# Token projections in split operands, a fourth bank for turned frames, and new orders on all engines

## The diff under test

Projection blocks 0 to 3 keep an early and a late part, the late part now in split operands; blocks 4 and 5 take all tokens at once. The turned, normalised tokens are kept split for all tokens, and the plain copy for the late ones is gone. Frames are turned through four banks in place of three. All pieces of W are asked for ahead of ScalarE's first work, the row vectors ahead of the columns, the gates and the QKV bias at other places. Two products of ones, which nothing reads, stand before the first frame products. The lists of all engines are put in another order.

```diff
+LATE_COLS = LATE_TOK + LATE_TOK % 2
...
-X_GROUP, X_BANKS, X_AT = 2, 3, 2 * P
+X_GROUP, X_BANKS, X_AT = 2, 4, 2 * P
 WQKV_PIECES = BLOCKS // 2
 PIECE = 2 * P
 A_BANKS, B_BANK = 3, 2
-ROPES = [(0, 2, True), (2, 4, True), (4, 5, True), (0, 4, False), (4, 5, False)]
+EARLY_PART, LATE_PART, WHOLE = range(3)
+PARTED = 4
+ROPES = [(0, 2, EARLY_PART), (2, 4, EARLY_PART), (4, 5, WHOLE), (0, 4, LATE_PART)]
...
-        hT_hi, hT_lo = sb("hT_hi", [P, KH, A_COLS], F32R), sb("hT_lo", [P, KH, A_COLS], F32R)
-        hT_late = sb("hT_late", [P, KH, LATE_TOK])
+        hT_hi, hT_lo = sb("hT_hi", [P, KH, LATE_TOK + A_COLS], F32R), sb("hT_lo", [P, KH, LATE_TOK + A_COLS], F32R)
...
-        x_bank, row_bank = [unit_bank, o_bank, turn_bank], [s_bank[0], s_bank[1], turn_bank]
+        x_bank, row_bank = [unit_bank, o_bank, s_bank[0], turn_bank], [s_bank[0], s_bank[1], turn_bank]
...
+            load_row_vectors()
             load_columns()
-            load_gates()
-            load_row_vectors()
             load_frames(0, 1)
             load_frames(0, 0)
             load_frames(0, 2)
...
-            load_wqkv(0)
+            load_gates()
             load_b()
             load_tables()
+            load_qkv_bias()
+            load_wqkv(0)
             load_unit(0)
             load_unit(1)
             load_wqkv(1)
             load_wqkv(2)
-            load_qkv_bias()
...
-                elif k == X_BANKS - 1:
-                    pe.wait_ge(rows_spread, len(ROWS))
+                elif k >= 2:
+                    pe.wait_ge(rows_spread, 2 * k - 3)
...
+            def keep_warm():
+
+                nc.tensor.matmul(acc[2][:], ones[:], ones[:].unsqueeze(1).broadcast_to([P, KH, P]), start=True, stop=True)
...
                 bank, cols = a_bank(n), slice(n * P, (n + 1) * P)
-                pe.wait_ge(hT_hi_s, 2)
+                tiles, tokens = (2, slice(LATE_TOK, LATE_TOK + A_COLS)) if n < PARTED else (NT, slice(0, TOK))
+                pe.wait_ge(hT_hi_s, tiles)
                 pe.wait_ge(wqkv_hi_s, n // 2 + 1)
                 if n == 1:
                     pe.wait_ge(hT_lo_s, 2)
                 elif n >= A_BANKS:
                     pe.wait_ge(a_out, n - A_BANKS + 1)
                 for k in range(KH):
-                    high_products(bank, wqkv_hi[:, k, cols], (hT_hi[:, k, :],), k == 0)
+                    high_products(bank, wqkv_hi[:, k, cols], (hT_hi[:, k, tokens],), k == 0)
                 pe.wait_ge(wqkv_lo_s, n // 2 + 1)
                 for k in range(KH):
-                    high_products(bank, wqkv_lo[:, k, cols], (hT_hi[:, k, :],))
-                pe.wait_ge(hT_lo_s, 2)
+                    high_products(bank, wqkv_lo[:, k, cols], (hT_hi[:, k, tokens],))
+                pe.wait_ge(hT_lo_s, tiles)
                 for k in range(KH):
-                    mm = low_product(bank, wqkv_hi[:, k, cols], hT_lo[:, k, :], k == KH - 1)
+                    mm = low_product(bank, wqkv_hi[:, k, cols], hT_lo[:, k, tokens], k == KH - 1)
                 mm.then_inc(a_acc, 1)
 
             def project_late(n):
 
+                bank, cols = b_bank(n), slice(n * P, (n + 1) * P)
                 pe.wait_ge(h_gained, n // B_BANK + 1)
-                pe.wait_ge(wqkv_here[n // 2], 16)
-                pe.wait_ge(hT_late_s, 1)
+                pe.wait_ge(hT_hi_s, NT)
+                pe.wait_ge(wqkv_lo_s, n // 2 + 1)
                 for k in range(KH):
-                    mm = nc.tensor.matmul(b_bank(n), wqkv_raw[n // 2][:, k, n % 2 * P:(n % 2 + 1) * P], hT_late[:, k, :],
-                                          start=(k == 0), stop=(k == KH - 1))
+                    high_products(bank, wqkv_hi[:, k, cols], (hT_hi[:, k, 0:LATE_COLS],), k == 0)
+                    high_products(bank, wqkv_lo[:, k, cols], (hT_hi[:, k, 0:LATE_COLS],))
+                pe.wait_ge(hT_lo_s, NT)
+                for k in range(KH):
+                    mm = low_product(bank, wqkv_hi[:, k, cols], hT_lo[:, k, 0:LATE_COLS], k == KH - 1)
                 mm.then_inc(b_acc, 1)
...
             warm_up()
-            spread_rows()
             x_turn(0)
             x_turn(1)
-            spread_f_bias()
+            spread_rows()
             x_turn(2)
+            x_turn(3)
+            keep_warm()
+            keep_warm()
+            x_product(1, 0)
             x_product(0, 0)
-            x_turn(3)
-            x_product(2, 0)
             x_turn(4)
-            x_product(1, 0)
             x_turn(5)
+            x_product(0, 1)
             x_product(1, 1)
-            x_product(0, 1)
             x_product(0, 2)
+            x_product(0, 3)
             x_product(1, 2)
-            x_product(0, 3)
+            x_product(0, 4)
             x_turn(6)
+            x_product(1, 3)
             x_turn(7)
-            x_product(1, 3)
-            x_product(0, 4)
             x_product(0, 5)
             x_product(1, 4)
+            x_product(1, 5)
+            spread_f_bias()
             x_product(0, 6)
             x_product(0, 7)
-            x_product(1, 5)
             fold_turn(0)
             x_product(1, 6)
+            x_product(1, 7)
             y_fold(0)
-            x_product(1, 7)
+            y_fold(1)
+            fold_turn(1)
+            x_product(2, 0)
             x_product(2, 1)
-            y_fold(1)
             x_product(2, 2)
             x_product(2, 3)
-            unit_product(0)
-            fold_turn(1)
             x_product(2, 4)
             x_product(2, 5)
             x_product(2, 6)
             x_product(2, 7)
             y_fold(2)
+            unit_product(0)
             h_turn(0)
             h_turn(1)
             unit_product(1)
             project(0)
             project(1)
             project(2)
+            h_turn(2)
             project(3)
             project(4)
-            h_turn(2)
-            project(5)
             project_late(0)
             project_late(1)
-            v_turn(0)
+            unit_product(2)
             project_late(2)
             project_late(3)
             scores(0)
+            unit_product(3)
+            project(5)
             scores(1)
-            project_late(4)
-            project_late(5)
-            unit_product(2)
+            v_turn(0)
             v_turn(1)
-            unit_product(3)
             scores(2)
             scores(3)
+            unit_product(4)
             values(0)
-            unit_product(4)
             values(1)
             unit_product(5)
...
             load_w(0)
-            extra_high()
             load_w(1)
-            gate_tanhs()
             load_w(2)
             load_w(3)
+            load_w(4)
+            extra_high()
             w_high(0)
-            load_w(4)
+            w_high(1)
+            x_high(0)
+            x_high(1)
             rows_out(0)
             rows_out(1)
             rows_out(2)
-            x_high(0)
-            x_high(1)
-            ffn_bias_out()
             x_high(2)
-            w_high(1)
+            w_high(2)
             x_high(3)
+            w_high(3)
             x_high(4)
-            w_high(2)
-            w_high(3)
             x_high(5)
             w_high(4)
             w_high(5)
+            w_high(6)
...
```

More of the change, by code:

```diff
@@ L194, in audio_tower @@
         (h_normed, h_turned, hT_hi_s, hT_lo_s, h_biased) = map(sem, ("h_normed", "h_turned", "hT_hi_s", "hT_lo_s", "h_biased"))
-        hT_late_s, tables_spread, mask_spread, keys_spread, early_padded = map(sem, (
-            "hT_late_s", "tables_spread", "mask_spread", "keys_spread", "early_padded"))
+        tables_spread, mask_spread, keys_spread, early_padded = map(sem, (
+            "tables_spread", "mask_spread", "keys_spread", "early_padded"))
         (wqkv_hi_s, wqkv_lo_s, wf_hi_s) = map(sem, ("wqkv_hi_s", "wqkv_lo_s", "wf_hi_s"))
@@ L238, in rope_tokens, with rope_count @@
         def rope_tokens(i):
-            return slice(LATE_TOK, TOK) if ROPES[i][2] else slice(0, LATE_TOK)
+            return (slice(LATE_TOK, TOK), slice(0, LATE_TOK), slice(0, TOK))[ROPES[i][2]]
+        def rope_count(i):
+            return (A_TOK, LATE_TOK, TOK)[ROPES[i][2]]
         def rope_block(i):
@@ L245, in rope_swap_of @@
         def rope_swap_of(i):
-            at, end, early = ROPES[i]
-            n = A_TOK if early else LATE_TOK
+            at, end, _ = ROPES[i]
+            n = rope_count(i)
             return swapped[:, i % 2, 0:(end - at) * n].rearrange("p (b t) -> p b t", t=n)
         def over_blocks(t, i):
-            at, end, early = ROPES[i]
-            return t[:, rope_tokens(i)].unsqueeze(1).broadcast_to([P, end - at, A_TOK if early else LATE_TOK])
+            at, end, _ = ROPES[i]
+            return t[:, rope_tokens(i)].unsqueeze(1).broadcast_to([P, end - at, rope_count(i)])
         def a_bank(n):
-            return early_bank[n % A_BANKS][:, 0:A_COLS]
+            return early_bank[n % A_BANKS][:, 0:A_COLS if n < PARTED else TOK]
         def b_bank(n):
```

(150 more changed lines are left out.)

## The computation

```python
def tower(x):                                   # x: 128 x 375 x 64
    x = x[:, :368].reshape(128, 23, 1024)       # 23 tokens per sequence
    h = layer_norm(x, g1, b1) @ W + b           # 1024 -> 512
    h = layer_norm(h, g2, b2)
    a = normalised(h)
    Q, K, V = a @ Wq + bq, a @ Wk + bk, a @ Wv + bv   # 16 heads, 4 key groups of 32
    Q, K = rope(Q), rope(K)
    W_ = softmax(mask(Q @ K.T * scale))         # causal
    h = h + (W_ @ V) @ Wo + bo
    soft = sigmoid(pweight) - sigmoid(nweight)  # 512 x 512 x 4 bits
    weight = einsum("oin,n->oi", soft, exps * sigmoid(mask_weight)) * scale
    return h + normalised(h) @ weight.T + bias  # all in float32
```

## Where the time went without the edit

| | before |
|---|---|
| median of 3 runs | 102.9 us (102.17 to 108.25) |
| profiled execution | 102.86 us, span 101.1 us on core 4 (cores 97.6 to 101.1) |
| TensorE busy | 90.9 us, 90% |
| VectorE, ScalarE, GpSimd busy | 63.6, 55.9, 39.1 us |
| mean granted TensorE clock | 0.932 (core 4) to 0.965 (core 7) |
| chain that ended last | PE 65%, DMA 11%, DVE 9%, issue 5% |

### One profiled run, no edit

One profiled execution on the slowest core, in us unless ns is written; L12 is line 12 of the kernel. 1 busy time (PEld: TensorE's weight loads), 2 busy tenths in 40 slices (PEclk: granted clock), 3 DMA queues, 4 the chain that ended last, 5 costly groups with the idle time before them and its releaser, 6 DMA issues.

```text
span 101.1 us, 2056 instructions; the slowest of 8 cores (97.6 to 101.1 us)
## 1 busy us (share of the span) xinstructions
PE 90.9 (90%) x742; PEld 62.4 (62%) x742; DVE 63.6 (63%) x146; ACT 55.9 (55%) x95; POOL 39.1 (39%) x54
## 2 busy tenths in 40 slices
PE   6998907689999999999999899999899999998970
PEld 3424305368788545655999988946365677676860
DVE  0038308627719059957999889998977866636230
ACT  5008514248058593466795699989986770634000
POOL 7400001305409926278728530415992252442000
PEclk9998597555799999999999999999999999999999
DMA  1278994879996699999790000004992000001131
GB/s 29 88 215 154 314 321 141 246 188 347 334 326 189 165 307 246 245 309 335 145 330 30 0 0 0 6 0 71 301 369 99 6 0 0 3 6 40 62 138 59
DMA packets 14264, 15.58 MB, mean 154 GB/s; under 512 B 1033, under 2 KB 12463, under 8 KB 14254
## 3 DMA queue, kind: packets, MB, share of 16 engines
q1 hardware_dynamic: 13150, 13.35, 45.2%
q10 hardware_dynamic: 1104, 2.10, 7.1%
HBM read 14.69 MB, written 0.75 MB: 153 GB/s over the span
## 4 chain that ended last, share of the span: by engine, by line
PE 65%; DMA 11%; DVE 9%; issue 5%; SPq 3%; POOL 2%; ACT 1%; DVEq 0%; POOLq 0%
PE acc_pair L370 14%; DMA row_stage<-in_x_rows 11%; PE acc L370 7%; PE unit_bank L598 7%; PE acc_pair L373 6%; PE acc L373 4%; PE s_bank L370 4%; PE acc_pair L475 4%; PE s_bank L512 3%; DVE h L1135 3%; PE acc_pair L432 2%; PE s_bank L373 2%; PE turn_o_bank L521 2%; PE turn_o_bank L403 2%; POOL qkv L967 2%
## 5 line engine op out<-in xcount | busy, mean ns | idle before, releaser
L370 PE MATMUL acc_pair<-weights,acts 128*128 128x512 f32 (+2 forms) x48 | 16.6, 448 | 0.3 <-issue 0.3
L946 POOL TENSOR_TENSOR weights<-w_stage,weights 128x512 fp32r<-128x512 f32 x4 | 5.1, 1283 | 23.1 <-ACT weights L710 23.1
L370 PEld LDWEIGHTS acc_pair<-weights,acts 128*128 128x128 f32 (+2 forms) x48 | 8.7, 202 | 4.5 <-issue 2.9
L373 PE MATMUL acc_pair<-weights,acts 128*128 128x512 f32 (+2 forms) x24 | 9.2, 423 | 0.0
L370 PE MATMUL acc<-weights,acts 128*127 128x512 f32 (+2 forms) x32 | 9.2, 401 | 0.0
L967 POOL TENSOR_TENSOR qkv<-qkv,cos_all 128x506 f32<-128x506 f32 (+3 forms) x5 | 5.3, 1076 | 8.1 <-DVE swapped L1157 8.0
L740 ACT ACTIVATE unit_stage<-unit_stage 128x1024 f32<-128x1024 f32 x8 | 8.0, 1053 | 0.0
L957 POOL TENSOR_TENSOR wqkv_lo<-wqkv_stage,wqkv_hi 128x1024 fp32r<-128x1024 f32 x3 | 7.1, 2379 | 0.8 <-ACT wqkv_hi L734 0.8
L403 PE MATMUL turn_o_bank<-ident,row_stage 125*128 125x125 f32 (+2 forms) x15 | 3.5, 357 | 4.2 <-issue 4.2
L1110 DVE TENSOR_TENSOR weights<-w_stage,weights 128x512 fp32r<-128x512 f32 (+1 forms) x6 | 5.2, 869 | 3.2 <-ACT weights L710 2.9
L370 PEld LDWEIGHTS acc<-weights,acts 128*127 128x127 f32 (+2 forms) x32 | 6.0, 203 | 1.6 <-issue 0.4
(11 more groups left out here) (182 smaller groups left out, 214.8 us busy)
## 6 DMA issues: line engine op xcount, KB each, us to landing
unit_stage<-in_ffn_units SPq DMA_DIRECT2D x4, 1024.0 KB, 8.4
w_stage<-in_ffn_units SPq DMA_DIRECT2D x2, 1024.0 KB, 7.8
row_stage<-in_ffn_units SPq DMA_DIRECT2D x2, 1024.0 KB, 10.8
w_stage<-in_W ACTq DMA_DIRECT2D x3, 512.0 KB, 10.3
wqkv_stage<-in_Wqkv SPq DMA_DIRECT2D x3, 512.0 KB, 10.2
w_stage<-in_Wo SPq DMA_DIRECT2D x4, 256.0 KB, 8.2
w_stage<-in_W ACTq DMA_DIRECT2D x2, 256.0 KB, 5.1
row_stage<-in_x_rows SPq DMA_DIRECT2D x4, 128.0 KB
```

Source lines behind the costliest of these rows:

```text
L370: nc.tensor.matmul(bank, lhs, rhs, start=first and n == 0, stop=False)
L373: return nc.tensor.matmul(bank, lhs, rhs, start=False, stop=last)
L946: nc.gpsimd.tensor_tensor(w_lo[:, k, :], w_raw[:, k, :], w_hi[:, k, :].bitcast(F32), ALU.subtract).then_inc(w_lo_s[True], 1)
```

## On the chip

Change in run time: +7.5%.

The kernel after takes 110.24 us (median of four executions, 110.11 to 110.36) against 102.53 us (median of four) for the kernel before: a ratio of 1.0754, with a 95% interval of 1.0681 to 1.0828. It is slower by 7.5%, where 101.5 us was forecast.

The account below looks back on a forecast made before the run. The prediction took TensorE to bound the kernel. Its terms, 1.5 us and 1.0 us off and 1.1 us on, led from 102.9 to 101.5 us, with a range of 98.0 to 104.5 us.

Parts of the forecast that it names:

- the start: Up to the first products: reordered requests, rows after two turns, filler and a later bias spread take 1.5 us off.
- The 5 us to be halved: Half-clock time on TensorE near the first products: about 5 us become 2.5 if the clock is back by 20 us.
- The way to the other side: At the start: W asked for whole delays the third frame group by 2 us, clock stays at half; 105.5 us.
- The projections: In the projection blocks: two whole blocks save 0.8 us, four split late parts add 1.9 us; 1.1 us more on TensorE.
- The new orders: In the statistics, the normalising and the attention: fewer gaps on TensorE, about 1 us off.

## Looking back

### Why the prediction was wrong

**The main cause.** The slowdown is in the first 27 us. W is asked for all at once, which delays the first frames from 9.0 to 15.4 us (median of the cores), and TensorE's list now has the spread of the row vectors behind the first two turns of those frames. An engine that works through a fixed list could do nothing else: on the slowest core TensorE stood idle for 9.9 us, lost its clock (granted 0.50 from 10 to 25 us, the 1.2 GHz level), and then had to do 5.4 us of row spread and 3.4 us of filler at half clock before the first product, which started at 26.3 us instead of 16.3 (medians of the cores). Putting W's requests back, with those of the gates and their tanh, took the kernel from 110.2 to 104.1 us. Putting the row spread back ahead of the turns, with W still asked for at once, took it to 105.8 us.

**It takes both halves.** W asked for at once in the old kernel cost nothing measurable: 102.2 us, ratio 1.0008 (0.9960 to 1.0056), although the first turn slipped from 9.0 to 14.9 us there too. The rows ran in the wait, and the second and third groups were then ready when asked for. The other half, the rows behind the turns with the frames on time, was not run by itself. The kernel with W's requests put back holds it, together with the filler and the new second half, and is 1.9 to 2.1 us slower than the old one in all. The filler cost 1.0 to 2.2 us in two other kernels and the new second half 0.8 to 1.0 us; if they cost as much there, at most 0.3 us is left for the rows. By this estimate the cost is the meeting of the two, each of which looks harmless.

**The step that failed: the start, forecast as 1.5 us off, measured as about 7 us on.** The forecast counted on two wide products that feed nothing (the filler) to bring the clock back by 20 us, at a cost that fell mostly where TensorE waited anyway. It gave the landing of the first frames no term. They came 6 us later, and the filler's place is behind the frames: nothing stood in the wait, and the filler ran from 23.8 to 27.4 us on the path. Its length was sized well (forecast 1.7 to 3.5 us, measured 3.4), but it was to lie mostly in a wait and to halve 5 us at half clock, a gain of 2.5 us. Measured, it gave back 1.2 to 1.7 us of its 3.4 and so cost 1.7 to 2.2 us: without it the kernel took 108.0 us and not 110.2. The clock was back at about 28 us on the slowest core and not by 20. The 5 us to be halved were also read from the slowest core alone: from 20 to 25 us the old kernel was granted 0.50 on core 4, but 0.70 to 1.00 on the seven others.

**The way to the other side was half seen.** The forecast also named a way to be slower: W asked for at once holds back the third group of frames by 2 us, the clock stays at half, and the time is 105.5 us. It was the first group, by 6 us, and the third was not late at all. What it lacked was to ask, for each wait that moves, what now stands behind it in the list: there the 5.4 us of rows stood, which the forecast mentioned ("the rows' spread comes after two turns") and gave no price.

The Trainium skill, page "DMA: Bandwidth & Descriptors", section "Why a DMA increments its semaphore by 16 and not by 1", says that a transfer issued by these queues runs on the largest number of engines up to 16 that divides its partitions. By that the frames' tiles of 125 and 115 partitions run on 5 engines and W's 128 on all 16, those 5 among them. The trace agrees in what it shows: in the slices of 0.75 us of the kernel after, from 12 to 18.75 us, the DMA engines are only 3 to 5 tenths busy (5/16 is 0.31), while until 15.4 us every compute engine waits for frames. DMA share and rate, 0 to 30 us:

```profile
DMA  0048999979899997533354334976999999999998
GB/s 0 0 49 284 280 139 151 150 183 284 304 336 277 224 139 277 201 135 124 117 194 158 113 115 125 138 159 181 344 246 245 266 347 311 341 317 292 258 322 244
```

The total rate thus says little of when the frames land. That the split over engines is the reason was not tried with another tiling.

**The projections: right.** Forecast 1.1 us more work on TensorE, since late parts were to become twelve short steps. A block of all tokens at once took 2.0 us as forecast and a late part 1.3 us instead of 1.4; the stage from the last fold product to the end grew by 0.8 us in the new kernel and by 1.0 us with the new second half on the old start. Twelve steps of 116 columns take almost as long as twelve of 254 (1.29 against 1.41 us, three fours of 0.47): splitting a narrow late part trades 0.97 us of full precision for 1.3 us.

**The new orders: forecast 1.0 us off, measured nothing in the second half.** TensorE was already busy there, 9.6 to 9.9 us of every 10 in the old kernel, and the stage's growth of 0.8 to 1.0 us is the projections' own (four early parts of 1.4 us, two whole blocks of 2.0 and 2.2, four late parts of 1.3 to 1.5, together 15.4 us, against six of 1.44 and six of 0.97, 14.5 us). The order of the other engines had next to no idle time of TensorE to remove. In the first half the new orders were not run apart from the rest.

**What stays open.** With the row spread back ahead of the turns and no filler, but W still asked for at once, 104.7 us are left, 2.5 us over the old kernel (ratio 1.0241), and 1.0 of them is the second half. The bias spread, moved from a wait to between the products (0.86 us at full clock, 37.65 us in the chain), and the wait for ScalarE's row banks (1.3 us) would be of a size to explain the rest; neither was undone alone, and nor was the fourth bank.

### What to carry to other kernels

When a change moves DMA requests and the list of an in-order engine together, price each wait with what stands behind it: work that needs nothing from the transfer belongs ahead of the wait, where it is free and ran at the full clock here, and the same 3 us cost 5.4 us behind it. Asking for a big operand sooner does not make it free; look at which small transfer the first consumer waits for. A filler behind the wait cost 1.0 to 2.2 us here; one inside the wait, which might have kept the clock, was not tried.

### What the runs showed of the hardware that was not expected

TensorE was busy for long stretches at half clock. With W's requests put back in their old places it worked without a gap from 9.53 us on, until 18.0 us turning frames and spreading rows from a single partition and then on the filler, and the granted clock was 0.50 from 10 to 20 us:

```profile
10.00:15.00 5.00, 5.00 (x10) 2.44 (x9) 1.11 (x2) 2.41 (x5) 1.27 (x1) 0.50 1.05 315
15.00:20.00 5.00, 5.00 (x11) 2.19 (x10) 3.60 (x6) 2.99 (x6) 0.55 (x1) 0.50 0.63 181
20.00:25.00 5.00, 5.00 (x21) 3.48 (x20) 1.01 (x2) 1.61 (x4) 0.74 (x1) 0.84 0.88 262
```

It was still 0.50 from 20 to 21 us, 0.72 over the next microsecond and 1.00 from 22 us, behind 3.4 us of full-width filler. The Trainium skill, page "TensorE: Matmul & The Clock Gate", section "What's actually happening", has a half-rate state for an idle array and a full-rate one for a busy array; in this stretch the profile calls the engine busy, and the granted clock is at the lower level all the same. Row spreads that follow the opening filler at once (from 6.41 us, in the kernel with the spread put back ahead of the turns) have the full clock, 1.00 from 5 to 10 us, and take 3.0 us. And a first group of frames that lands 6 us later cost the old kernel no time that could be measured (ratio 1.0008, 0.9960 to 1.0056).
